# Spreading softmax inverses over partitions: two f16 products in place of one float32 product

**Profiler page.** One profiled execution on the slowest core, in us unless ns is written; L12 is line 12 of the kernel. 1 busy time (PEld: TensorE's weight loads), 2 busy tenths in 40 slices (PEclk: granted clock), 3 DMA queues, 4 the chain that ended last, 5 costly groups with the idle time before them and its releaser, 6 DMA issues.

```text
span 2847.4 us, 60943 instructions
## 1 busy us (share of the span) xinstructions
PE 2626.4 (92%) x25216; PEld 1631.1 (57%) x25216; DVE 1549.1 (54%) x2883; ACT 1814.3 (64%) x2576; POOL 1669.9 (59%) x1201
## 2 busy tenths in 40 slices
PE   8487789999999999999999999999999999999798
PEld 5344444565646665466655665466645656467446
DVE  4244565456655666456654656456564566546524
ACT  1176677656776667756676667766676567766341
POOL 0376777646675657746675556756676466755330
PEclk8598899999999999999999999999999999999999
DMA  5278997778866997888967888678968889668703
GB/s 188 65 140 164 171 185 146 154 152 171 180 135 138 178 172 152 145 155 169 184 136 144 159 170 173 137 152 152 195 138 154 154 173 179 138 128 142 171 16 75
DMA packets 1328516, 429.11 MB, mean 151 GB/s; under 512 B 1252336, under 2 KB 1301616, under 8 KB 1324784
## 3 DMA queue, kind: packets, MB, share of 16 engines
q1 hardware_dynamic: 1328240, 425.22, 75.6%
HBM read 100.06 MB, written 23.07 MB: 43 GB/s over the span
## 4 chain that ended last, share of the span: by engine, by line
PE 68%; POOL 7%; DVE 6%; DMA 6%; ACT 5%; issue 4%; SPq 0%; ACTq 0%
PE work L776 38%; PE work L852 12%; PE scores L805 9%; PE scores L776 8%; DMA probs_t<-probs_hl 6%; POOL probs_hl L1217 3%; ACT probs L951 2%; PE work L827 2%; DVE small L1038 1%; ACT probs_hl L965 1%; DVE work L1092 1%; POOL nat L1222 1%; POOL g L1222 1%; DVE x_z L1130 1%; ACT staging L982 1%
## 5 line engine op out<-in xcount | busy, mean ns | idle before, releaser
L1038 DVE TENSOR_REDUCE small<-scores 128x1 f32<-128x1024 f32 x576 | 700.5, 1216 | 657.8 <-PE scores L805 375.2
L1217 POOL TENSOR_TENSOR probs_hl<-probs,probs_hl 128x1024 f16<-128x1024 f32 x477 | 1014.0, 2133 | 51.7 <-ACT probs_hl L965 51.0
L951 ACT ACTIVATE probs<-scores,small 128x1024 f32<-128x1024 f32 x576 | 688.6, 1195 | 516.5 <-DVE small L1043 513.9
L965 ACT ACTIVATE probs_hl<-probs 128x1024 f16<-128x1024 f32 x512 | 535.5, 1046 | 10.4 <-DMA probs_t<-probs_hl 6.6
L1228 POOL TENSOR_TENSOR att_u<-pv_staging,att_u 128x256 f16<-128x256 f32 (+1 forms) x171 | 92.0, 549 | 597.0 <-DVE pv_staging L1084 591.9
L776 PE MATMUL work<-z,wqkv_pair 128*128 128x512 f16 x1536 | 373.7, 398 | 67.0 <-POOL z L1253 28.5
L805 PE MATMUL scores<-nat 64*128 64x512 f16 x3072 | 383.5, 383 | 37.0 <-ACT probs L951 36.7
L852 PE MATMUL work<-probs_t,nat 128*64 128x256 f16 x6144 | 369.0, 278 | 45.3 <-DMA probs_t<-probs_hl 45.3
L852 PEld LDWEIGHTS work<-probs_t,nat 128*64 128x64 f16 x6144 | 345.3, 112 | 51.6 <-DMA probs_t<-probs_hl 32.4
L776 PE MATMUL work<-probs_t,att_u 128*128 128x128 f16 x6144 | 353.9, 219 | 2.4 <-DMA probs_t<-probs_hl 2.4
L776 PEld LDWEIGHTS work<-probs_t,att_u 128*128 128x128 f16 x6144 | 343.7, 98 | 15.1 <-issue 11.1
(11 more groups left out here) (119 smaller groups left out, 2586.1 us busy)
## 6 DMA issues: line engine op xcount, KB each, us to landing
wide<-w_wide SPq DMA_DIRECT2D x23, 1024.0 KB, 6.0
wide<-x SPq DMA_DIRECT2D x21, 1024.0 KB, 6.1
wqkv_pair<-w_pairs SPq DMA_DIRECT2D x32, 512.0 KB, 4.9
y<-x_z SPq DMA_DIRECT2D x32, 512.0 KB, 5.0
probs_t<-probs_hl SPq DMA_TRANSPOSE x576, 4.5
wqkv_pair<-w_pairs SPq DMA_DIRECT2D x32, 256.0 KB, 3.9
z_staging<-x SPq DMA_DIRECT2D x32, 256.0 KB, 3.7
att_u<-x SPq DMA_DIRECT2D x16, 512.0 KB, 4.8
```

What stands on the lines that cost most here:

```text
L951: nc.scalar.activation(probs32[k % P32_SLOTS], scores[:, k % BANKS0, :, :].rearrange("p a t -> p (a t)"), ACT.Exp, bias=exp_bias[:, k % BA ...
L965: nc.scalar.activation(probs_hi[k % BOTH_SLOTS], probs32[k % P32_SLOTS], ACT.Copy, scale=scale)\
L1038: v.tensor_reduce(neg_max[:, k % BANKS0:k % BANKS0 + 1], scores[:, k % BANKS0, :, :], AX.XY, ALU.max, negate=True).then_inc(neg_max_done, 1)
L1217: g.tensor_tensor(probs_lo[k % BOTH_SLOTS], probs32[k % P32_SLOTS], probs_hi[k % BOTH_SLOTS], ALU.subtract).then_inc(lo_by_gpsimd, 1)
```

**Timings so far.**

| what | value |
| --- | --- |
| time, median of 3 runs | 2849.14 us (2849.07 to 2849.25) |
| the profiled execution: its own time, its span | 2849.48 us, 2847.4 us |
| TensorE (PE) busy | 2626.4 us, 92% |
| DVE busy | 1549.1 us, 54% |
| ACT, POOL busy | 1814.3 us (64%), 1669.9 us (59%) |
| chain that ended last | PE 68%, POOL 7%, DVE 6%, DMA 6%, ACT 5%, issue 4% |
| the spreading product, L827 | 1024 records, 85.2 us busy, 288 ns mean |
| PE's waits, 400 to 2600 us | DVE pv_staging 24.6, DMA probs_t 23.8, POOL z 12.4, ACT probs 9.7, POOL x_z 4.0, ACT staging 3.7, issue 1.9 us |
| granted clock, 1600 to 2300 us | 0.99 |

**Reference program.**

```python
xn = group_norm(x, norm_w, norm_b)
qkv = jnp.einsum('oc,bchw->bohw', qkv_w, xn).reshape(B, 3 * C, T) + qkv_b[None, :, None]
qkv = qkv.reshape(B * heads, 3 * ch, T)
q, k, v = jnp.split(qkv, 3, axis=1)
w = jnp.einsum('bct,bcs->bts', q * scale, k * scale)
w = jax.nn.softmax(w, axis=-1)
a = jnp.einsum('bts,bcs->bct', w, v)
h = a.reshape(B, C, H, W)
h = jnp.einsum('oc,bchw->bohw', proj_w, h) + proj_b[None, :, None, None]
return x + h
```

**Change tried.** The inverse, scaled by 2^22, is split into a high and a low f16 half, by two more VectorE operations for each tile. Each float32 product with the identity becomes two f16 products that add up in PSUM, and the copy to SBUF takes the scale out. The two waits for `inv0_done` now count three steps per tile. An f16 identity is made once.

```diff
+INV_SC = 2.0 ** 22
...
+        idbuf = sb("ident_halves", P, F16)
+        invbuf = sb("inverse_halves", 16, F16)
...
+        inv_hl = invbuf[:, :].rearrange("p (s k) -> p s k", s=2)
...
+                v.tensor_copy(idbuf[:, :], ident)
...
                 def spread_inverse(out, col, rows):
-                    return nc.tensor.matmul(out, row_inv[:, col:col + 1].broadcast_to([P, rows]), ident,
-                                            start=True, stop=True)
+
+                    for s in range(2):
+                        nc.tensor.matmul(out, inv_hl[:, s, col:col + 1].broadcast_to([P, rows]), idbuf[:, :],
+                                         start=(s == 0), stop=(s == 1))
...
-                    pe.wait_ge(inv0_done, INV0_NO[(b, 2 * q + 1)] + 1)
+                    pe.wait_ge(inv0_done, 3 * INV0_NO[(b, 2 * q + 1)] + 3)
...
                 def invert_sums(k, tile):
+
                     dve.wait_ge(exp_done, k + 1)
-                    cols = row_cols(0, tile)
+                    cols, done = row_cols(0, tile), 3 * INV0_NO[(UNIT_PERIOD[k], tile)]
                     v.reciprocal(row_inv[:, cols], row_sum[:, cols]).then_inc(inv0_done, 1)
+                    dve.wait_ge(inv0_done, done + 1)
+                    v.tensor_scalar(inv_hl[:, 0, cols], row_inv[:, cols], INV_SC, None, ALU.mult).then_inc(inv0_done, 1)
+                    dve.wait_ge(inv0_done, done + 2)
+                    v.scalar_tensor_tensor(inv_hl[:, 1, cols], row_inv[:, cols], INV_SC, inv_hl[:, 0, cols], ALU.mult,
+                                           ALU.subtract).then_inc(inv0_done, 1)
...
-                    v.tensor_copy(nrm, out[:, 2 * P:4 * P]).then_inc(nrm_copied, 1)
+                    v.tensor_scalar(nrm, out[:, 2 * P:4 * P], 1.0 / INV_SC, None, ALU.mult).then_inc(nrm_copied, 1)
```

More of the change, by code:

```diff
@@ L202 @@
     UNIT_SLOT[(_layer, _slot[0] - _layer, _u)] = _slot
+UNIT_PERIOD = {k: slot[0] for slot, k in UNIT_NO.items()}
 def unit_no(layer, b, u):
```

**Outcome.** Run time went up by 0.67%.

| what | before | after |
| --- | --- | --- |
| median | 2849.11 us (2843.47 to 2849.25, 4 runs) | 2867.18 us (2864.0 to 2871.34, 4 runs) |
| ratio to before | | 1.0067, 95% interval 1.0051 to 1.0082 |
| the profiled execution: its own time, its span | 2849.48 us, 2847.4 us | 2864.0 us, 2861.9 us |
| PE busy | 2626.4 us | 2598.9 us |
| DVE busy | 1549.1 us | 1917.3 us |

The change made the kernel 0.67% slower, about 19 us (the medians differ by 18 us), where 10 us less had been forecast. TensorE's busy time fell by 27.5 us, as it was meant to. DVE's rose by 368 us.

A forecast was written before the change was run, and what follows sets the result against it. The prediction took TensorE to bound the kernel where the change acts. From 2849 us it took 23 for shorter bursts, added 6 for knock-on delays and 7 for saving lost to transposes or exponentials: 2839 us, range 2824 to 2851.

The forecast's parts named there:

- TensorE bounds the kernel: Where the change acts, TensorE is busy 92% of the span and has 68% of the chain of waits.
- The burst was put at 0.30 us: Eight f16 products spreading the inverses on TensorE: 0.30 us in place of 0.48, 128 times, saving 23 us.
- 7 of 23: 7 us of the saving charged for moments when transposes or exponentials hold TensorE anyway.
- such operations take 0.15 us: Two tiny DVE operations per tile, the second starting 0.18 us after the first: 0.36 us a tile, 92 us in all.
- The charge of 6 us for knock-on delays: Added DVE work delaying TensorE where it already waits for DVE or for a transpose: 6 us.
- DVE's room on average: DVE, 54% busy, was taken to have room on average for the added operations.
- The way to the other side: Burst stays at 0.44 us, saving 5; a fifth of DVE's 92 us lands on TensorE's waits: 2862 us.

**Why the prediction was wrong.**

The prediction said that TensorE bounds the kernel and that the time saved by a shorter burst of the eight products that spread the inverses mostly reaches the end. That was right. The burst was put at 0.30 us, between bounds of 0.25 and 0.44; it measured 0.25 us, so TensorE gave back 29 us of stream time instead of 23. With the products changed alone and the halves left constant, the kernel took 0.9937 of the time before, 18 us less. So 11 of the 29 us did not reach the end, where 7 of 23 had been set aside for moments at which transposes or exponentials hold TensorE: a fair size. In the trace of that run the wait for transposes had grown by 4 us and the one for exponentials not at all, so the place of the other 7 us stays open.

The step that failed is the price of the two operations on DVE: "such operations take 0.15 us", 0.36 us a tile, 92 us in all. They took 0.78 and 0.82 us on average, 409 us in all. The price had been read from a reciprocal and from a product on one element, and neither form ever waits for GpSimd. The two that were added do: one multiplies two elements per partition from SBUF to SBUF, the other reads two tensors from SBUF. In the trace of the changed kernel they started 294 times while a GpSimd operation ran, and in 293 of these cases they were not done before it ended. GpSimd is busy 58% of the span, mostly with operations of 0.4 to 2.1 us.

The main cause of the measured outcome is this wait. All 293 long records of the two operations end within 60 ns of the end of a GpSimd operation. With the two replaced by float32 reciprocals of the same 128x2, in the same place and with the same waits between them (and constant halves), they took 0.166 us each, and the kernel took 0.9953 of the time before (0.9936 to 0.9969) instead of 1.0067 (1.0051 to 1.0082): about 33 us hang on the form of the two operations alone. With the split put on DVE and the float32 product kept, the kernel took 1.0141 of the time before, 40 us more.

The charge of 6 us for knock-on delays was of the right size for operations as short as those it was worked out for: the two reciprocals cost some 5 us over the products alone (0.9953 against 0.9937), which isn't clear of the noise. For the real ones it was far too low, as 40 us were lost. DVE's room on average, 54% busy, did not take them up, because the two operations stand in DVE's order in front of the next row maximum. One pair met two GpSimd operations and ran from 1732.97 to 1736.57 (two free ones would have taken 0.3 us), and the row maximum, whose scores were done at 1733.44, started at 1736.49, 3.1 us late. Such delays went on to the exponentials, to z, to the residual and to the inverses themselves: TensorE's waits for all that comes from DVE or behind it grew by 54 us in the trace, while its wait for transposes fell by 13 us.

The way to the other side that was named, 2862 us, came near the measured 2867 us, but by another sum: a burst of 0.44 us that saves little, and a fifth of 92 us. That it came near was luck: in fact the burst saved the most that was thought possible, and DVE's work was four times as long. The range, 2824 to 2851 us, held no case in which a tiny operation is long.

A sign of it stood in the trace before. The timeline of GpSimd, then that of DVE, of the kernel before:

```profile
1009.99 2.13 POOL L1217 TENSOR_TENSOR probs_hl<-probs,probs_hl 128x1024 f16<-128x1024 f32 x1
```

```profile
1008.38 0.42 DVE L1130 CAST z<-z_staging 128x512 f16<-128x512 f32 x1
...
1010.53 1.87 DVE L1130 CAST z<-z_staging 128x512 f16<-128x512 f32 x1 [0.35 <-ACT z_staging L1010]
1012.32 0.15 DVE L1049 RECIPROCAL small<-small 128x2 f32<-128x2 f32 x1
```

The same cast takes 0.42 us once and 1.87 us two microseconds later, when it starts under a GpSimd operation that ends at 1012.12; the cast ends 0.28 us after that. Of the 128 casts of this line the 35 that started with no GpSimd operation running took 0.41 to 0.43 us, and the 93 that started while one ran took 0.43 to 2.35 us. A duration that varies fourfold on one shape was the sign here of an operation that waits inside its own record.

The Trainium skill, "GPSIMD Engine Reference", section 8 "Key points", states that GpSimd shares its SBUF interfaces with VectorE, with contention when DVE instructions run in a 2-port perf mode or have two SBUF inputs. The measurements agree for the forms with two inputs, and for the others if they run in such a mode: of six forms tried by turns, a product of two elements with a constant had a median of 0.83 us, the same with a per-partition scalar 0.48 us, and two-tensor forms 0.87 us on two elements and 0.81 us on one, all with maxima of 1.7 to 2.1 us. The Trainium skill, "VectorE: DVE Perf Modes", section "What auto-detection actually checks", gives a 2-port mode to an operation with a single source and its destination in SBUF, if the outermost dimensions of the two, those of one element not counted, are both even or equal. The product with a constant on two elements fits it, and it waited. On one element no such dimension is left, and the product took 0.156 to 0.158 us every time. The reciprocal on two elements took 0.165 to 0.168 us every time. The trace doesn't record the mode: that the last two run without a 2-port mode is inferred from their times, not shown.

**What to carry to other kernels.**

The price of a small VectorE operation beside a busy GpSimd is that of its form: take it from a row with the same operation, the same number of SBUF tensor inputs and the same number of elements per partition, and look at its minimum and maximum, not at the median of a similar one. When TensorE's work is lightened by giving VectorE more, look at what stands behind the new work in VectorE's order, since a stall there reaches TensorE whatever VectorE's average share is. If an operation has to stand under a GpSimd operation, one of the forms that never waited here (the reciprocal, the product with a constant on one element) is worth a trial; no run here made the halves that way.

**What the runs showed of the hardware.**

The waiting works both ways. In the kernel after, VectorE's two-tensor subtraction and GpSimd's began together (timelines of 455 to 500 us, both engines):

```profile
460.31 1.21 DVE L1081 TENSOR_TENSOR probs_hl<-probs,probs_hl 128x1024 f16<-128x1024 f32 x1
460.32 3.17 POOL L1233 TENSOR_TENSOR probs_hl<-probs,probs_hl 128x1024 f16<-128x1024 f32 x1
```

GpSimd's operation has a median of 2.13 us in this kernel and took 3.17 us here, 1.04 us more, about as long as VectorE's ran on. It is no single case: 21 of the 477 GpSimd operations of this kind took 3.17 to 3.19 us, each started within 25 ns after such a subtraction on VectorE, and no other took over 2.4 us. The one that came second was held till about the end of the first, inside its own record, so that neither the list of waits nor the idle time shows it: the two operations of the split, L1062 and L1064, have 8.8 us of idle time before each and 409 us of busy time together.

Eight f16 products with 64 columns of weights and 128 columns of input, by turns for two halves of the array, hold TensorE for 0.25 us, 31 ns each, where 48 products of twice the input, between two starts 2.72 us apart in the same trace, took 57 ns each.
